# Attention rows packed into 51 partitions, and repeated parts made by the DMA writes instead of VectorE

### What is the reference?

```python
x = x + self_attn(layernorm(x))         # rope(q), rope(k); softmax(q k^T * 8**-0.5) v; proj + bias
x = x + cross_attn(layernorm(x), ctx)   # causal and padding mask
x = x + moe(layernorm(x))               # top 2 of 8 experts, silu(x w1) * (x w3) @ w2
```

### What does the change do?

The rows are packed: 48 stacked rows, the padding row at 48, the two shift rows at 49 and 50. Self scores_a contracts over 48 rows, cross scores_a over 49, scores_b over 51; no row is cleared, and the padding row of q gets zeros (self) or ones (cross) by a DMA at the start. The tiles of parts hold high, mid and low once. VectorE's repeat copies are gone, and six DMAs on the SyncE queue write one sequence, each as soon as its part is there, some with a repeated source.

```diff
-ROWS = 96
-SHIFT_ROW = 64
+KA_SELF, KA_CROSS, KB = QK_ROWS, QK_ROWS + 1, QK_ROWS + 3
+SHIFT_ROW = 49
...
-        parts = sb("parts", [P, 2, 16, P], BF16)
+        parts = sb("parts", [P, 2, 2, 3, P], BF16)
...
             def write_parts(n):
                 tile = parts[:, n % 2] if n < NB else parts_x[:, n % 2]
+                sp.wait_ge(hi_done if n < NB else hix_done, n % NB + 1)
+                sp.dma_start(scratch[n, 0][:, 0:3, :], tile[:, 0, 0:1, :].to_broadcast([P, 3, P])).then_inc(written[n], 16)
+                sp.dma_start(scratch[n, 1][:, 5, :], tile[:, 1, 0, :]).then_inc(written[n], 16)
+                sp.wait_ge(mid_done if n < NB else midx_done, n % NB + 1)
+                sp.dma_start(scratch[n, 0][:, 3:5, :], tile[:, 0, 1:2, :].to_broadcast([P, 2, P])).then_inc(written[n], 16)
+                sp.dma_start(scratch[n, 1][:, 3:5, :], tile[:, 1, 0:2, :]).then_inc(written[n], 16)
                 sp.wait_ge(lo_done if n < NB else lox_done, n % NB + 1)
-                sp.wait_ge(rep_done if n < NB else repx_done, n % NB + 1)
-                sp.dma_start(scratch[n].rearrange("a p s t -> p a (s t)"),
-                             tile[:, 0:2 * SLOTS, :].rearrange("p (a s) t -> p a (s t)", a=2)).then_inc(written[n], 16)
+                sp.dma_start(scratch[n, 0][:, 5, :], tile[:, 0, 2, :]).then_inc(written[n], 16)
+                sp.dma_start(scratch[n, 1][:, 0:3, :], tile[:, 1]).then_inc(written[n], 16)
...
-            for p in range(START - 2):
-                stack_self(p)
-                if p == 2:
-                    put_shift(0)
+            write_parts(0)
+            write_parts(1)
+            read_rows(0, q_rows)
+            write_parts(2)
+            read_rows(1, q_rows)
+            write_parts(3)
+            read_rows(2, q_rows)
+            put_shift(0)
+            write_parts(4)
+            read_rows(3, q_rows)
...
-            def repeat(tile):
-                by8 = tile.rearrange("p (a s) t -> p a s t", a=2)
-                dve.tensor_copy(by8[:, :, 1:3, :], by8[:, :, 0:1, :].to_broadcast([P, 2, 2, P]))
-                return dve.tensor_copy(tile[:, 5:12:6, :], tile[:, 3:8:4, :])
...
-            for b in range(2):
-                dve.memset(k_rows[:, b].bitcast(U32), 0).then_inc(k_zero, 1)
-            dve.memset(q_rows[:, 0].bitcast(U32), 0).then_inc(q_zero[0], 1)
+            dve.memset(zero_rows[:].bitcast(U32), 0)
...
```

More of the change, by code:

```diff
@@ L111, in decoder_block @@
         one_rows = sb("one_rows", [2, 4 * P], BF16)
+        zero_rows = sb("zero_rows", [2, 4 * P], BF16)
         mask_i = sb("mask_i", [NB, P], I32)
@@ L144, in decoder_block, with rows_of @@
         rest = sb("rest", [P, 2, 2, P], F32)
-        parts = sb("parts", [P, 2, 16, P], BF16)
+        parts = sb("parts", [P, 2, 2, 3, P], BF16)
         rest_x = sb("rest_x", [P, 2, 2, P], F32)
-        parts_x = sb("parts_x", [P, 2, 16, P], BF16)
+        parts_x = sb("parts_x", [P, 2, 2, 3, P], BF16)
         q_room = sb("q_room", [P, NB, NH * P], BF16)
-        q_rows = q_room[0:ROWS, :, :].rearrange("p b (h t) -> p b h t", h=NH)
-        qx_rows = sb("qx_rows", [ROWS, NB, NH, P], BF16)
-        k_rows = sb("k_rows", [ROWS, NB, NH, P], BF16)
+        q_rows = q_room[0:KB, :, :].rearrange("p b (h t) -> p b h t", h=NH)
+        qx_rows = sb("qx_rows", [KB, NB, NH, P], BF16)
+        k_rows = sb("k_rows", [KB, NB, NH, P], BF16)
+        def rows_of(tile, n, first, count):
+            return tile[first:first + count, n % NB, :, :]
         v_aug = sb("v_aug", [P, NB, NH, 32], F32)
@@ L190, in decoder_block @@
         const_h = sem("const_h")
-        q_zero = [sem(f"q_zero{b}") for b in range(NB)]
-        k_zero, k_ones = sem("k_zero"), sem("k_ones")
-        qx_zero, qx_ones = sem("qx_zero"), sem("qx_ones")
+        k_consts, q_consts, qx_consts = sem("k_consts"), sem("q_consts"), sem("qx_consts")
         v_zero, v_one = [sem("v_zero0"), sem("v_zero1")], sem("v_one")
@@ L201, in decoder_block @@
         qkv_ready, rope_done, v_ready, v_taken = sem("qkv_ready"), sem("rope_done"), sem("v_ready"), sem("v_taken")
-        sum_done, hi_done, rest_done, mid_done, lo_done, rep_done = (
-            sem("sum_done"), sem("hi_done"), sem("rest_done"), sem("mid_done"), sem("lo_done"), sem("rep_done"))
+        sum_done, hi_done, rest_done, mid_done, lo_done = (
+            sem("sum_done"), sem("hi_done"), sem("rest_done"), sem("mid_done"), sem("lo_done"))
         qkvx_ready, hix_done, vx_taken = sem("qkvx_ready"), sem("hix_done"), sem("vx_taken")
-        restx_done, midx_done, lox_done, repx_done = sem("restx_done"), sem("midx_done"), sem("lox_done"), sem("repx_done")
+        restx_done, midx_done, lox_done = sem("restx_done"), sem("midx_done"), sem("lox_done")
         written = [sem(f"written{n}") for n in range(NA)]
@@ L238, in decoder_block @@
         FIRST_SPLITS = [(NA - 2, 2), (NA - 1, 3)]
-        QX_CLEAR = 8
         GATE_STEP, GATE_ITEM = (NA - 1, 2), 4
@@ L274, in read_rows @@
             def read_rows(n, q_to):
-                sp.wait_ge(written[n], 16)
+                sp.wait_ge(written[n], 96)
                 for t, to in enumerate((q_to, k_rows)):
-                    sp.dma_start(to[0:QK_ROWS, n % NB, :, :],
-                                 scratch[n, t].rearrange("(h d) s t -> (d s) h t", d=DH)).then_inc(stacked[n], 16)
+                    sp.dma_start(rows_of(to, n, 0, QK_ROWS), scratch[n, t].rearrange("(h d) s t -> (d s) h t", d=DH)).then_inc(stacked[n], 16)
@@ L282, in _ @@
             sp.wait_ge(const_h, 1)
-            sp.wait_ge(k_zero, NB)
             sp.dma_start(k_rows[SHIFT_ROW:SHIFT_ROW + 2, :, :, :],
-                         one_rows[:].unsqueeze(1).to_broadcast([2, NB * NH // 4, 4 * P])).then_inc(k_ones, 16)
+                         one_rows[:].unsqueeze(1).to_broadcast([2, NB * NH // 4, 4 * P])).then_inc(k_consts, 16)
             sp.dma_start(k_rows[PAD_ROW:PAD_ROW + 1, :, :, :],
-                         pad_rows[:].unsqueeze(1).to_broadcast([NB, NH, P])).then_inc(k_ones, 16)
+                         pad_rows[:].unsqueeze(1).to_broadcast([NB, NH, P])).then_inc(k_consts, 16)
@@ L288, in write_parts @@
+            sp.dma_start(q_rows[PAD_ROW:PAD_ROW + 1, :, :, :],
+                         zero_rows[0:1].unsqueeze(1).to_broadcast([1, NB * NH // 4, 4 * P])).then_inc(q_consts, 16)
+            sp.dma_start(qx_rows[PAD_ROW:PAD_ROW + 1, :, :, :],
+                         one_rows[0:1].unsqueeze(1).to_broadcast([1, NB * NH // 4, 4 * P])).then_inc(qx_consts, 16)
             def write_parts(n):
                 tile = parts[:, n % 2] if n < NB else parts_x[:, n % 2]
+                sp.wait_ge(hi_done if n < NB else hix_done, n % NB + 1)
[4 more added lines that the diff above has]
+                sp.dma_start(scratch[n, 1][:, 3:5, :], tile[:, 1, 0:2, :]).then_inc(written[n], 16)
@@ L296, in put_shift @@
             def put_shift(n):
                 sp.wait_ge(nmT_taken, n + 1)
-                sp.wait_ge(sa_ready, NU * (n + 1))
-                rows = q_rows if n < NB else qx_rows
-                sp.dma_start(rows[SHIFT_ROW:SHIFT_ROW + 2, n % NB, :, :], shift[:, n % 2, :])\
+                sp.dma_start(rows_of(q_rows if n < NB else qx_rows, n, SHIFT_ROW, 2), shift[:, n % 2, :])\
                     .then_inc(shifted[n], 16)
-            def stack_self(p):
-                sp.wait_ge(q_zero[p], 1)
-                read_rows(p, q_rows)
@@ L315, in _ @@
                 if n - 2 + LEAD_PREP < NB:
-                    stack_self(n - 2 + LEAD_PREP)
+                    read_rows(n - 2 + LEAD_PREP, q_rows)
                 b = n - 4
                 if 0 <= b < NB:
[L319 to L323, removed]
                     sp.wait_ge(sb_ready, NU * (b + 1))
@@ L380, in scores_a @@
                 n, g = divmod(u, NU)
-                b = n % NB
                 if g == 0:
                     pe.wait_ge(stacked[n], 32)
-                if u == 0:
-                    pe.wait_ge(k_ones, 32)
                 if u == NB * NU:
-                    pe.wait_ge(qx_ones, 16)
-                q = q_rows if n < NB else qx_rows
+                    pe.wait_ge(k_consts, 32)
+                    pe.wait_ge(qx_consts, 16)
+                q, count = (q_rows, KA_SELF) if n < NB else (qx_rows, KA_CROSS)
                 if u < 2:
@@ L396, in scores_a @@
                     h = g * GH + j
-                    mm = pe.matmul(bank[:, j * P:(j + 1) * P], q[:, b, h, :], k_rows[:, b, h, :],
+                    mm = pe.matmul(bank[:, j * P:(j + 1) * P], rows_of(q, n, 0, count)[:, h, :],
+                                   rows_of(k_rows, n, 0, count)[:, h, :],
                                    start=(n < NB or j == 0), stop=(n < NB), skip_group_check=True)
@@ L406, in scores_b @@
                 n, g = divmod(u, NU)
-                b = n % NB
+                if u == 0:
+                    pe.wait_ge(k_consts, 32)
+                    pe.wait_ge(q_consts, 16)
                 if g == 0:
@@ L414, in scores_b @@
```

(65 more changed lines are left out.)

### What does the profiler show before the change?

One profiled execution on the slowest core, in us unless ns is written; L12 is line 12 of the kernel. 1 busy time (PEld: TensorE's weight loads), 2 busy tenths in 40 slices (PEclk: granted clock), 3 DMA queues, 4 the chain that ended last, 5 costly groups with the idle time before them and its releaser, 6 DMA issues.

```text
span 223.4 us, 5115 instructions
## 1 busy us (share of the span) xinstructions
PE 196.5 (88%) x1812; PEld 153.7 (69%) x1812; DVE 161.2 (72%) x457; ACT 104.7 (47%) x228; POOL 102.5 (46%) x155
## 2 busy tenths in 40 slices
PE   0589448979589999999999979999999999999993
PEld 0489336766367776767666646578998889888893
DVE  6788977769988787789888874676655755564554
ACT  7344533456357666656756664542325423223220
POOL 7553372658462222365756656255444334533300
PEclk9999955799799999999999995599999999999999
DMA  5727798775257657666654355000000001000001
GB/s 164 190 75 144 151 160 117 144 144 76 88 104 114 129 121 135 121 137 141 120 98 145 123 151 156 3 0 1 3 0 0 3 0 47 0 3 0 0 1 50
DMA packets 39043, 18.76 MB, mean 84 GB/s; under 512 B 26626, under 2 KB 38890, under 8 KB 39018
## 3 DMA queue, kind: packets, MB, share of 16 engines
q1 hardware_dynamic: 37658, 16.47, 36.3%
q10 hardware_dynamic: 1360, 1.97, 3.0%
HBM read 11.35 MB, written 6.82 MB: 81 GB/s over the span
## 4 chain that ended last, share of the span: by engine, by line
PE 61%; DVE 12%; issue 3%; POOL 1%; ACT 0%; DVEq 0%; ACTq 0%
PE bank_r L477 13%; PE bank_r L435 7%; PE bank_b L415 4%; PE bank_a L397 4%; PE bank_b L463 3%; PE bank_b L465 3%; PE bank_b L464 3%; PE bank_a L463 3%; PE bank_a L464 3%; PE bank_a L465 3%; PE bank_m L545 3%; PE bank_a L401 2%; PE bank_m L518 2%; DVE neg_max L782 2%; DVE xn L772 1%
## 5 line engine op out<-in xcount | busy, mean ns | idle before, releaser
L782 DVE TENSOR_REDUCE neg_max<-bank_a 128x4 f32<-128x512 f32 x64 | 43.0, 677 | 2.9 <-PE bank_a L397 2.9
L709 ACT ACTIVATE probs<-bank_b 128x512 f32<-128x512 f32 x64 | 37.7, 598 | 12.7 <-PE bank_b L415 12.3
L477 PEld LDWEIGHTS bank_r<-w_sb,q_room 128*128 128x128 f32 x256 | 30.7, 192 | 1.2
L477 PE MATMUL bank_r<-w_sb,q_room 128*128 128x128 f32 x256 | 31.1, 275 | 0.0
L435 PE MATMUL bank_r<-probs,v_aug 128*32 128x128 f32 x512 | 29.3, 304 | 0.0
L1102 POOL TENSOR_SCALAR_AFFINE_SELECT probs<-probs 128x512 f32<-128x512 f32 x32 | 20.8, 657 | 12.9 <-ACT probs L709 12.6
L657 ACT ACTIVATE q_room<-bank_a 128x512 f32<-128x512 f32 x16 | 9.6, 599 | 36.1 <-PE bank_a L465 36.1
L1069 POOL TENSOR_SCALAR w_hi<-q_room 128x512 fp32r<-128x512 f32 x14 | 8.7, 620 | 31.5 <-PE bank_b L465 31.5
L901 DVE SCALAR_TENSOR_TENSOR res<-bank_r,gates,res 128x128 f32<-128x128 f32 x64 | 18.0, 345 | 6.2 <-PE bank_r L477 6.2
L889 DVE TENSOR_TENSOR q_room<-bank_b,q_room 128x512 f32<-128x512 f32 x16 | 11.1, 692 | 11.4 <-ACT q_room L657 11.4
L889 DVE TENSOR_TENSOR q_room<-bank_a,q_room 128x512 f32<-128x512 f32 x16 | 11.0, 690 | 11.4 <-ACT q_room L657 11.4
(11 more groups left out here) (149 smaller groups left out, 455.8 us busy)
## 6 DMA issues: line engine op xcount, KB each, us to landing
k_rows<-scratch SPq DMA_DIRECT2D x16, 192.0 KB, 4.5
scratch<-parts_x SPq DMA_DIRECT2D x8, 384.0 KB, 3.9
q_room<-in_L_ffn_w_dram SPq DMA_DIRECT2D x8, 256.0 KB, 3.0
scratch<-parts ACTq DMA_DIRECT2D x5, 384.0 KB, 3.9
q_room<-scratch SPq DMA_DIRECT2D x8, 192.0 KB, 3.9
qx_rows<-scratch SPq DMA_DIRECT2D x8, 192.0 KB, 3.9
scratch<-parts SPq DMA_DIRECT2D x3, 384.0 KB, 3.1
w_sb<-in_L_ffn_w_dram SPq DMA_DIRECT2D x4, 256.0 KB, 3.8
```

Source lines behind the costliest of these rows:

```text
L477: mm = pe.matmul(bank_r[k % 2][:, bb * P:(bb + 1) * P], hid[:, k % 2, c, bb * P:(bb + 1) * P], w2_sb[:, k % NE, c, :], start=(c == 0), sto ...
L709: act.activation(probs[:, u % PR, :], bank_b[u % 2][:, :], ACT.Exp, scale=SCALE)\
L782: dve.tensor_reduce(neg_max[:, n % 2, g * GH:(g + 1) * GH], bank_a[u % 2][:, :].rearrange("p (h k) -> p h k", h=GH), AX.X, ALU.max, negate ...
```

### How fast was the old version?

| | |
|---|---|
| median of 3 runs | 226.35 us (225.5 to 227.16) |
| span of the profiled execution | 223.4 us |
| TensorE matmul busy | 196.5 us (88%) |
| VectorE busy | 161.2 us (72%) |
| ScalarE busy | 104.7 us (47%) |
| GpSimd busy | 102.5 us (46%) |
| DMA packets | 39043, of them 26626 under 512 B |
| chain that ended last | PE 61%, DVE 12% |

### Faster or slower?

The kernel now needs 29.2% more time.

The changed kernel takes 290.64 us (median of 5 runs, 288.14 to 291.30) against 225.50 us for the kernel before in the same runs: a ratio of 1.292, 95% interval 1.281 to 1.303. It is slower by 65 us, far outside the range.

What follows compares the result with a forecast made beforehand. TensorE, always busy from 80 to 100 us, was taken as the bound, so gains come only where it waits: 2.4 + 0.7 + 0.7 - 0.5 = 3.3 us saved, giving 223.0 us, range 219.5 to 227.0 us.

Steps and rivals of the forecast that it cites:

- TensorE's narrower contraction: Score matmuls: contracting over fewer partitions was counted as worth nothing, 0 us, since the columns stay.
- The strongest case that I had named against the forecast: Start: nearly full DMA needs 1 us more for each of five sequences, late rows prolong lower clock; 229 us.
- 0.5 us net for the writing: Six writes per sequence instead of one, on one queue: taken to cost 0.5 us net, as first parts' writes start earlier.
- The 2.4 us for the stall at 53 to 59 us: TensorE stands still 2.45 us behind VectorE's copies beside GpSimd's clears; removing both was to gain 2.4 us.
- the 0.7 us counted for the remaining copies between 108 and 130 us: Copies between 108 and 130 us, partly on the chain of waits: removing them was to gain perhaps 0.7 us.
- The 0.7 us counted at the front: Start: VectorE's three clears ahead of the first statistics go; gain 0.7 us, as constants and weights must still land.

### Why was the prediction wrong?

The prediction was 223.0 us, from 219.5 to 227.0; the time was 290.64 us.

The step that failed is the sentence that TensorE's narrower contraction counts as nothing because the columns stay. For a single matmul it holds: at the granted clock 1.00 one over 48 partitions takes 219 ns and one over 96 takes 218 ns. What it left out is the clock. The main cause of the slowdown is that the attention's score matmuls over 48 to 51 partitions leave TensorE at its lower clock of 1.2 GHz: with nothing changed but the contraction of those matmuls, and the place of the two shift rows with it, the kernel took 288.91 us against 227.40 us, which is 61.5 us of the 65.1 us that the whole change cost. With the six writes and without the repeat copies, but over 96 partitions and with the clears, it took 227.38 us. Between 80 and 100 us the changed kernel ran 142 matmuls at a granted clock of 0.50 where the kernel before ran 262 at 1.00, both with TensorE busy for all 20 us. The 3.6 us left over may be nothing: the intervals of the two ratios, 1.281 to 1.303 and 1.266 to 1.288, overlap.

In the matmuls that were 96 partitions wide and now are 51, 45 partitions held only zeros. They cost the matmul no time and added nothing to the result, but with them the attention ran at 1.00 for most of its time. Nor was it the gap in the start: the kernel before falls to 0.50 in its start and again at 59 us, and its clock comes back each time.

The Trainium skill, on the page "TensorE: Matmul & The Clock Gate", Part 1, says that the throttled state is the default and that activity, how busy TensorE has been recently, releases it. If "busy" is read as the busy time of a profile, this case's trace disagrees: 146.00 of 146 us busy, from 60 to 206 us, at 0.50. What else the word may stand for was not measured here; that the narrower contraction changed the outcome was, by the run in which it changed and only the shift rows moved with it.

The strongest case that I had named against the forecast did name the lower clock, but as a consequence of late rows, with 229 us. The rows were late at first only: the first sequence's scores began at 24.21 us instead of 22.24 us, the third sequence's at 34.83 us instead of 34.48 us. DMA packets rose from 39043 to 54705, 40% more, but the time that they took on the hardware queues' 16 engines rose only from 39.3% of 223.4 us (87.8 us) to 34.6% of 286.4 us (99.1 us), by 13%. I had allowed 0.5 us net for the writing. In the kernel with the writes and over 96 partitions the third sequence's scores came 0.68 us later than before (35.16 us), so that was about right in size.

The 2.4 us for the stall at 53 to 59 us, where TensorE waits behind two VectorE copies that run beside GpSimd's clears, was argued from the copies and the clears going together. With the copies gone, the clears kept and six writes for one, nothing was gained in the median (227.38 us against 227.40 us; one run of ten took 219.65 us), and other VectorE instructions were stretched beside the clears: a cast to 1.94 us, a normalising step to 4.24 us. So it seems that the clears, more than the copies, are what that stall hangs on; the clears were not taken away alone. The changed kernel has neither, and its casts take 0.33 us at most; but it ran at half clock there, so what the removal is worth at full clock was not measured. That would need the packed rows at full clock, and no such kernel was run. The same goes for the 0.7 us counted for the remaining copies between 108 and 130 us.

The page "SBUF — State Buffer" of the Trainium skill, "Who interferes with whom", says that a cast or a tensor_scalar of VectorE can, under conditions on its operands, take the port pair that it shares with GpSimd, and that the one that comes second waits for the whole instruction of the first. The trace agrees as to the instructions: the two stretched ones are a CAST and a TENSOR_SCALAR, beside MEMSETs of GpSimd. It goes beyond one instruction, though: three clears took 2.72 us from 53.60 us on, and the CAST, begun at 54.42 us, ended behind the last of them.

The 0.7 us counted at the front, for VectorE's clears ahead of the first statistics, came out as 0.5 us: the first transpose started at 5.81 us instead of 6.30 us. It was lost again before the first scores, because the first read now stands behind the second sequence's write on one queue and was issued at 19.29 us instead of 17.30 us.

### What carries over to other kernels?

A matmul over fewer partitions took the same time at the same clock (219 ns over 48 partitions, 218 ns over 96), but here, where such matmuls make up much of TensorE's work, they cost the clock itself: 61.5 us of 227.40 us. Before packing a contraction (or unpacking a padded one), look at the granted clock of that stretch, and after the change look at it first: TensorE busy all the time with half as many matmuls per stretch is the sign. Zero rows in a contraction are not waste until the clock has been seen without them.

An instruction that is stretched by a neighbour on another engine need not be the cost itself: here, with two stretched copies taken away, a cast and a normalising step in their place were stretched.

### What did the hardware show that was not expected?

TensorE stood at 1.2 GHz for about 150 us while the profile shows it busy without a break, and left that state (at about 207 us) only with the last of the attention and the first matmuls of the experts, which contract over 128 partitions.

A stand-still of 0.68 us, at 52 us, was followed by the fall of the clock in the kernel with 48 to 51 partitions; one of 0.80 us, at 66 us, was not in the kernel with 96.

Making only one of the two kinds of score matmul narrow did not halve the loss (17 us, whichever it was, against 61.5 us with both). Those two kernels got their clock back in the same place, between 90 and 96 us, where cross-attention's first score matmuls, with their mask matmul over 128 partitions, take over from self-attention's (they begin at 88.3 us in the one and 89.4 us in the other); that this mask matmul is what lifted the clock was not tried, and in the kernels with both narrow it did not.
